# Both row normalisations moved from VectorE to ScalarE, routing steps that read PSUM, and a new order on all engines

## What was changed

The two normalisations become ScalarE activations with a scale and a bias; GpSimd forms the bias with one more small operation in each of them. In routing, the exponentials go to unused columns of the PSUM bank that holds the scores, and the two masked steps read an operand from PSUM; the last step becomes a tensor_scalar. The bank table and the lists of steps of SyncE, TensorE, ScalarE, GpSimd and VectorE are all reordered, in the first tiles, the loop and the last tiles. The matmuls are the same in number and shape. The diff is cut to its core; of the lists it shows the place of `row_norm` on ScalarE and the whole loop of GpSimd.

```diff
@@ -65,22 +65,22 @@
-    "pair": (3, 3, 3, 0, 1, 3, 2, 2, 0, 2, 2, 2, 0, 0, 3, 0,),
-    "out": (0, 0,),
...
+    "pair": (1, 0, 0, 1, 0, 2, 0, 3, 1, 0, 0, 1, 0, 3, 1, 0,),
+    "out": (0, 1,),
...
-        sc = sb("sc", [P, 4, EXPERTS])
+        sc = sb("sc", [P, 3, EXPERTS])
...
-                act.activation(sc[:, 3, :], sc[:, 0, :], ACT.Exp, bias=rt[:, 0:1],
+                act.activation(product("f", 1, tile)[:, ZB:ZB + EXPERTS], sc[:, 0, :], ACT.Exp, bias=rt[:, 0:1],
                                scale=lns[2][:, 15:16]).then_inc(ge_done, 1)
...
+            def q_norm(tile, h):
+                if h == 0:
+                    act.wait_ge(rstd_step[0], at(tile, 4, 4))
+                cols = slice(h * 512, (h + 1) * 512)
+                act.activation(xq[:, cols], xq[:, cols], ACT.Identity, bias=lns[0][:, 14:15],
+                               scale=lns[0][:, 15:16]).then_inc(xq_used, 1)
+
+            def row_norm(tile):
+                act.wait_ge(rstd_step[1], at(tile, 3, 3))
+                if at(tile, 2, 0) > 0:
+                    act.wait_ge(ut_done, at(tile, 2, 0))
+                act.activation(un[:, :], x1[:, :], ACT.Identity, bias=lns[1][:, 14:15],
+                               scale=lns[1][:, 15:16]).then_inc(u_ready, 1)
+
...
+                                   ALU.subtract).then_inc(kl_done, 1)
+
             def row_scale(j, tile):
 
-                st, step, steps = lns[j], rstd_step[j], 3 if j == 0 else 2
+                st, step, steps = lns[j], rstd_step[j], (4, 3, 2)[j]
                 pool.wait_ge(ln_step[j], at(tile, LN_STEPS, LN_STEPS))
                 pool.tensor_scalar(st[:, 14:15], st[:, 13:14], EPS, HEAD_DIM if j == 0 else 1.0,
                                    ALU.add, ALU.mult).then_inc(step, 1)
@@ -1032,12 +1063,13 @@
                 pool.tensor_tensor(st[:, 15:16], st[:, 14:15], minus_half[:, :], ALU.pow).then_inc(step, 1)
                 if j == 0:
                     pool.wait_ge(step, at(tile, steps, 2))
+                    pool.tensor_tensor(st[:, 14:15], st[:, 12:13], st[:, 15:16], ALU.mult).then_inc(step, 1)
+                    pool.wait_ge(step, at(tile, steps, 3))
                     pool.tensor_scalar(st[:, 15:16], st[:, 15:16], -1.0, None, ALU.mult).then_inc(step, 1)
-
-            def k_low(tile, b):
-                pool.wait_ge(kh_done, at(tile, BPT, b + 1))
-                pool.tensor_tensor(kt[:, b, 1, :, 0:2 * P], kr[:, :, :], kt[:, b, 0, :, 0:2 * P].bitcast(F32),
-                                   ALU.subtract).then_inc(kl_done, 1)
+                elif j == 1:
+                    pool.wait_ge(step, at(tile, steps, 2))
+                    pool.tensor_scalar(st[:, 14:15], st[:, 12:13], st[:, 15:16], -1.0,
+                                       ALU.mult, ALU.mult).then_inc(step, 1)
 
 ...
 
-            def q_norm(tile, h):
-                if h == 0:
-                    dve.wait_ge(rstd_step[0], at(tile, 3, 3))
-                cols = slice(h * 512, (h + 1) * 512)
-                dve.tensor_scalar(xq[:, cols], xq[:, cols],
-                                  lns[0][:, 12:13], lns[0][:, 15:16], ALU.subtract, ALU.mult).then_inc(xq_used, 1)
-
-            def row_norm(tile):
-                dve.wait_ge(rstd_step[1], at(tile, 2, 2))
-                if at(tile, 2, 0) > 0:
-                    dve.wait_ge(ut_done, at(tile, 2, 0))
-                dve.tensor_scalar(un[:, :], x1[:, :], lns[1][:, 12:13], lns[1][:, 15:16],
-                                  ALU.subtract, ALU.mult).then_inc(u_ready, 1)
-
             def normalisers(tile):
                 for b in range(BPT):
                     dve.wait_ge(den_moved[b], at(tile, 64, 64))
@@ -1483,11 +1501,11 @@
                     lambda: dve.match_replace(sc[:, 1, :], top[:, 0, :], sc[:, 0, :], -MAX_FLOAT),
                     lambda: dve.max(top[:, 1, :], sc[:, 1, :]),
                     lambda: dve.match_replace(sc[:, 2, :], top[:, 1, :], sc[:, 1, :], -MAX_FLOAT),
-                    lambda: dve.tensor_tensor(sc[:, 1, :], sc[:, 2, :], sc[:, 0, :], ALU.not_equal),
-                    lambda: dve.tensor_tensor_reduce(gate, sc[:, 1, :], sc[:, 3, :], 1.0, 0.0,
+                    lambda: dve.tensor_tensor(sc[:, 1, :], sc[:, 2, :], product("f", 1, tile)[:, BOTTLE - ZB:ZB], ALU.not_equal),
+                    lambda: dve.tensor_tensor_reduce(gate, sc[:, 1, :], product("f", 1, tile)[:, ZB:ZB + EXPERTS], 1.0, 0.0,
                                                      ALU.mult, ALU.add, rt[:, 1:2]),
                     lambda: dve.reciprocal(rt[:, 2:3], rt[:, 1:2]),
-                    lambda: dve.tensor_tensor(rt[:, 2:3], rt[:, 2:3], lns[2][:, 15:16], ALU.mult),
+                    lambda: dve.tensor_scalar(rt[:, 2:3], rt[:, 2:3], lns[2][:, 15:16], None, ALU.mult),
                 )[k]().then_inc(route, 1)
...
-                    u_high(it - 1, 1)
+                pair_copy(it, 6)
                 exp(it, 18)
-                pair_copy(it, 6)
+                if on(it - 1):
+                    row_norm(it - 1)
+                pair_copy(it, 7)
+                pair_copy(it, 8)
                 exp(it, 19)
...
+                k_low(it, 1)
+                q_low(it, 1)
+                if on(it - 1):
+                    last_shift(it - 1, 3)
+                k_low(it, 2)
+                if on(it - 2):
+                    row_scale(2, it - 2)
                 if on(it + 1):
                     row_scale(0, it + 1)
-                if on(it - 2):
-                    row_scale(2, it - 2)
-                if on(it + 1):
-                    k_low(it + 1, 0)
                 last_shift(it, 0)
+                k_low(it, 3)
                 if on(it - 1):
                     last_share(it - 1, 0)
                     residual(it - 1, 0)
                     last_share(it - 1, 1)
                     residual(it - 1, 1)
+                last_shift(it, 1)
+                if on(it - 1):
                     first_residual(it - 1, 0)
                     first_residual(it - 1, 1)
-                last_shift(it, 1)
-                if on(it + 1):
-                    k_low(it + 1, 1)
+                if on(it + 1):
+                    last_product(it + 1, 0)
+                    k_low(it + 1, 0)
                 if on(it - 1):
                     row_scale(1, it - 1)
                 if on(it + 1):
-                    last_product(it + 1, 0)
                     last_sum(it + 1, 0)
                     last_mask(it + 1, 0)
+                last_shift(it, 2)
+                if on(it + 1):
                     last_product(it + 1, 1)
-                    k_low(it + 1, 2)
-                last_shift(it, 2)
-                if on(it + 1):
                     last_sum(it + 1, 1)
                     last_mask(it + 1, 1)
                     q_low(it + 1, 0)
-                    k_low(it + 1, 3)
-                    q_low(it + 1, 1)
-                last_shift(it, 3)
...
-            move_den(29, 3); load_keys(31, 2); store_q(31); load_context(30, 1); load_context(30, 2)
-            load_context(30, 0); load_residual(30); load_last(31); move_q(31); load_keys(31, 3); load_context(30, 3)
-            move_den(30, 1); move_den(30, 0); store_last(31); turn_last(31); move_den(30, 2); store(28)
-            move_den(30, 3); load_context(31, 1); load_context(31, 2); load_context(31, 0); load_residual(31)
-            load_context(31, 3); move_den(31, 1); move_den(31, 0); move_den(31, 2); store(29); move_den(31, 3)
...
+            load_residual(30); load_context(31, 0); store(28); turn_last(31); load_context(30, 2); move_den(30, 2)
+            move_den(30, 3); move_den(31, 0); move_den(31, 1); store(29); load_context(31, 2); load_residual(31)
+            load_context(31, 1); move_den(31, 2); load_context(31, 3); move_den(31, 3); store(30); store(31)
...
-            expand(30, 0, 0, 2); u_chunk(31, 0); expand(30, 0, 2, 4); u_chunk(31, 1); convolve(31, 0, 0, 4)
-            convolve(31, 1, 0, 8); expand(30, 1, 0, 1); z_chunk(31, 0, 1); z_chunk(31, 1, 1); expand(30, 1, 1, 4)
-            experts(31, 1, 0, 8); experts(31, 0, 0, 8); gated_chunk(31); expand(31, 0, 0, 4); expand(31, 1, 0, 4)
...
+            out_chunk(31, 0); experts(30, 0, 3, 4); out_chunk(31, 1); experts(30, 0, 4, 8); gated_chunk(30)
+            expand(30, 0, 0, 4); expand(30, 1, 0, 2); u_chunk(31, 0); expand(30, 1, 2, 4); u_chunk(31, 1)
+            convolve(31, 0, 0, 4); convolve(31, 1, 0, 8); z_chunk(31, 0, 1); z_chunk(31, 1, 1); experts(31, 1, 0, 8)
+            experts(31, 0, 0, 8); gated_chunk(31); expand(31, 0, 0, 4); expand(31, 1, 0, 4)
...
```

More of the change, by code:

```diff
@@ L67 @@
 BANKS = {
-    "pair": (3, 3, 3, 0, 1, 3, 2, 2, 0, 2, 2, 2, 0, 0, 3, 0,),
-    "out": (0, 0,),
[L70 to L78, removed]
+    "pair": (1, 0, 0, 1, 0, 2, 0, 3, 1, 0, 0, 1, 0, 3, 1, 0,),
+    "out": (0, 1,),
+    "u": (3, 1,),
+    "z": (0, 3,),
+    "g": (1,),
+    "y": (2, 1,),
+    "f": (3, 2,),
+    "b": (1, 2,),
+    "o": (3, 2, 1, 1,),
+    "keys": (1,),
```

(160 more changed lines are left out.)

455 lines of the change are left out of this document (168 added, 287 removed).

## What the kernel has to compute

```python
def _layernorm(x, axis=-1, eps=1e-05):
    m = jnp.mean(x, axis=axis, keepdims=True)
    v = jnp.var(x, axis=axis, keepdims=True)
    return (x - m) / jnp.sqrt(v + eps)
...
# xattn: 32 heads of 32 in 8 groups, keys = values = ctx
scores = jnp.einsum('bsgrd,btgd->bgrst', xq, xk) / math.sqrt(HEAD_DIM) + mask
probs = jax.nn.softmax(scores.astype(jnp.float32), axis=-1)
out = jnp.einsum('bgrst,btgd->bsgrd', probs, xv)
...
# attn: a causal convolution of each row of 1,024 with K
y = jnp.fft.irfft(jnp.fft.rfft(u, n=n) * jnp.fft.rfft(K, n=n), n=n)[..., :L]
return y + D[0] * u
...
# ffn: 64 experts of rank 8, the best 16 are gated
scores = jnp.einsum('bsr,er->bse', jnp.einsum('bsd,rd->bsr', x, Wq_w), keys)
top_vals, top_idx = jax.lax.top_k(scores, TOP_K)
gate = jnp.sum(jax.nn.one_hot(top_idx, 64) * jax.nn.softmax(top_vals)[..., None], axis=-2)
out = jnp.einsum('bsn,on->bso', (z * gate), B_w) * SCALING
...
x = x + xattn(_layernorm(x), ctx, ctx, 0, mask)
x = x + attn(_layernorm(x), ...)
x = x + ffn(_layernorm(x), ...)
```

## Baseline

| | before |
|---|---|
| time, median of 3 | 1329.04 us (1326.31 to 1329.27) |
| profiled execution | 1327.04 us, span 1325.2 us |
| TensorE busy | 1254.0 us (95%) |
| VectorE busy | 1188.7 us (90%) |
| ScalarE busy | 1052.7 us (79%) |
| GpSimd busy | 825.3 us (62%) |
| 0 to 100 us: TensorE busy | 7.10 + 21.78 + 26.14 us |
| 1250 to 1325 us: TensorE busy | 35.83 + 28.47 us |

### Profiler output for the unedited kernel

How to read it: one execution, slowest core, us unless ns; L and a number is a source line. 1 busy time by engine, 2 the same in 40 slices (tenths; PEclk the granted TensorE clock), 3 DMA queues, 4 the chain that set the end, 5 groups by cost and what they waited for, 6 DMA issues and landing times.

```text
span 1325.2 us, 42088 instructions
## 1 busy us (share of the span) xinstructions
PE 1254.0 (95%) x13676; PEld 1072.6 (81%) x13676; DVE 1188.7 (90%) x3656; ACT 1052.7 (79%) x3233; POOL 825.3 (62%) x1195
## 2 busy tenths in 40 slices
PE   2678999999999999999999999999999999999987
PEld 1567888888888888888888888888888888888876
DVE  7889999999999999999999999999999999999753
ACT  3688888888888888888888888888888888888841
POOL 5456666766666676666667666666766666676420
PEclk9979999999999999999999999999999999999999
DMA  7654445545444554544455444445544444454200
GB/s 215 153 163 115 123 111 134 143 128 147 119 125 111 133 145 135 139 126 123 107 131 147 136 135 128 121 109 129 150 137 132 132 118 110 127 150 118 67 18 32
DMA packets 270939, 166.44 MB, mean 126 GB/s; under 512 B 195433, under 2 KB 253298, under 8 KB 270722
## 3 DMA queue, kind: packets, MB, share of 16 engines
q1 hardware_dynamic: 270722, 163.74, 45.5%
HBM read 128.50 MB, written 34.08 MB: 123 GB/s over the span
## 4 chain that ended last, share of the span: by engine, by line
PE 77%; DVE 10%; ACT 4%; issue 4%; POOL 2%; SPq 1%; DMA 1%; DVEq 0%; ACTq 0%; POOLq 0%
PE ps_p L566 23%; PE ps_p L637 16%; PE ps_p L665 14%; PE ps_p L652 11%; PE ps_p L598 7%; PE ps_s L578 6%; ACT pr L826 3%; DVE ms L1363 2%; DVE sc L1487 2%; DVE x L1449 2%; DVE sc L1486 1%; POOL lastp L1063 1%; ACT ots L778 1%; SPq L384 1%; DVE x L1218 0%
## 5 line engine op out<-in xcount | busy, mean ns | idle before, releaser
L826 ACT ACTIVATE pr<-ms,negmax 128x256 f32<-128x256 f32 x1024 | 514.0, 505 | 29.7 <-DVE negmax L1363 29.7
L1363 DVE CUSTOM_DVE_ANT_0 ms<-ps_s,neg_mask,last 128x256 f32<-128x256 f32 x1024 | 460.0, 472 | 32.6 <-PE ps_s L578 32.6
L778 ACT ACTIVATE pts<-ps_p 128x512 f32<-128x512 f32 x512 | 296.3, 595 | 85.3 <-PE ps_p L566 85.1
L566 PE MATMUL ps_p<-ident,pr 128*128 128x128 f32 x2048 | 304.0, 278 | 10.7 <-ACT pts L778 2.9
L566 PEld LDWEIGHTS ps_p<-ident,pr 128*128 128x128 f32 x2048 | 235.0, 141 | 48.5 <-issue 20.2
L826 ACT ACTIVATION_READ_ACCUMULATOR pr<-ms,negmax 128x1 f32 x1024 | 200.4, 196 | 0.0
L1039 POOL TENSOR_TENSOR kt<-kr,kt 128x512 fp32r<-128x512 f32 x128 | 165.6, 1293 | 17.2 <-ACT kt L778 17.0
L652 PE MATMUL ps_p<-wa_hi,ut_hi 128*128 128x288 f32 x512 | 167.1, 326 | 0.5 <-ACT pts L778 0.4
L1063 POOL TENSOR_TENSOR lastp<-lastp 128x256 f32<-128x256 f32 (+4 forms) x320 | 139.6, 436 | 22.5
L652 PE MATMUL ps_p<-wa_hi,ut_lo 128*128 128x288 f32 x512 | 150.9, 295 | 0.0
L652 PE MATMUL ps_p<-wa_lo,ut_hi 128*128 128x288 f32 x512 | 150.6, 294 | 0.0
(11 more groups left out here) (138 smaller groups left out, 2792.4 us busy)
## 6 DMA issues: line engine op xcount, KB each, us to landing
kx<-in_ctx SPq DMA_DIRECT2D x512, 64.0 KB, 2.5
cx<-in_ctx SPq DMA_DIRECT2D x128, 256.0 KB, 4.1
xq<-in_x SPq DMA_DIRECT2D x32, 512.0 KB, 4.1
turn_q<-xq SPq DMA_DIRECT2D x32, 512.0 KB, 3.6
qx<-turn_q SPq DMA_DIRECT2D x128, 128.0 KB, 3.2
xr<-in_x SPq DMA_DIRECT2D x32, 512.0 KB, 3.8
out_x<-tmp SPq DMA_DIRECT2D x32, 512.0 KB, 2.7
dn<-den SPq DMA_DIRECT2D x512, 2.0 KB, 2.0
```

The source lines that it names most:

```text
L566: mm = pe.transpose(into[:, j * P:(j + 1) * P], source, ident[:, :])
L778: return act.activation(out, in_, ACT.Copy, scale=scale)
L826: act.activation(pr[:, b % 2, g, :], ms[:, n % MS, :], ACT.Exp, bias=negmax[:, n % MS:n % MS + 1], scale=-1.0, accum_out=den[:, b, g:g + 1 ...
L1363: dve.tensor_tensor_reduce(ms[:, n % MS, :], ps_s[:, g % GPH, g // GPH * SW:(g // GPH + 1) * SW], neg_mask[:, 0:SW], 1.0, last[:, it % 2, ...
```

## A guess before measuring

The prediction took TensorE to bound the steady part, with some 13 us of idle time to win back. From 1329 us it took 6 for out_half's waits and 3 for the first and last tiles: 1320 us, range 1308 to 1335.

## On the chip

Change in run time: -1.6%.

| | before | after |
|---|---|---|
| time, median | 1328.42 us (1326.31 to 1329.27, 4 runs) | 1306.99 us (1301.54 to 1309.6, 4 runs) |
| ratio to before | | 0.9836, 95% interval 0.9802 to 0.987 |
| profiled execution | 1327.04 us, span 1325.2 us | 1306.38 us, span 1304.6 us |

The change makes the kernel 21.4 us faster.

What follows compares the result with a forecast made beforehand.

Steps and rivals of the forecast that it cites:

- TensorE bounds the steady part, and only its idle time can be won back, some 13 us.: From 100 to 1,250 us, TensorE's idle time is 1.1%, some 13 us, the most an unchanged matmul count can win back.
- The wait for out_half goes, 6 us off.: Steady part: most of TensorE's 8.5 us in 28 waits for VectorE's out_half should go, 6 us off.
- VectorE's load falls from 93% to 81%, and this lets the wait go.: Steady part: VectorE gives up at least 4.5 us of a tile of about 39 us, falling from 93% to about 81%.
- The most loaded helper falls from 93% to 90%.: Steady part: ScalarE gains 2.5 us a tile, 84% to 90%, becoming the most loaded helper in place of VectorE at 93%.
- 3 us from the first and last tiles.: Outside the steady part: new lists, earlier expansion ahead of tile 29's store and shorter normalisations, 3 us off, 8 either way.
- The way to the other side: ScalarE waits 4 to 5 us a tile for the bias.: row_norm behind exp 18 waits for GpSimd's bias; ScalarE reaches 100%, 0.5 us a tile, 1344 us; chance of slower 0.22.

## Review

### Why the prediction was wrong in size and right in direction

The main cause of the 21 us is that TensorE no longer stalls in each tile behind `out_half`, the two VectorE steps that read the attention output from PSUM and so release its bank. TensorE's listed waits for it fell from 8.5 us in 28 waits to 1.5 us in 3. `out_half` was late because, close ahead of each half, a routing step with two SBUF inputs was held on VectorE until an operation of GpSimd had ended. With the routing steps alone changed in the old kernel, a tile went from 38.57 to 37.62 us and the kernel from 1328.2 to 1299.6 us. In that comparison the stalls were 0.75 us a tile behind `out_half` and 0.15 us behind the row normalisation, 0.94 us with some smaller ones: three times the 0.30 us a tile that the profile listed. The forecast was 1320 us, 1308 to 1335; the 1307.0 us measured lie just under it.

- *TensorE bounds the steady part, and only its idle time can be won back, some 13 us.* The first half was right, the second is the step that failed. From 100 us on, about 12,050 matmuls took 1,100 us before and 1,080 us after; TensorE's idle time fell by 10.2 us and its busy time by another 9.8 us. A matmul of the experts starts 0.13 us behind the one before but counts as busy for 0.29 us, so up to 0.16 us of each stall hid in busy time (0.59 us between two starts showed 0.30 us of idle time), and the two stalls around the row transposes (0.09 and 0.06 us) hid altogether. The Trainium skill, page "Perfetto Trace Analysis", section "Identifying the Most-Contended Engine", says that matmul busy time is not a good measure of how close one is to the limit. The trace agrees: 593.34 of 600 us were busy, which leaves 1.1%, and 2.2% of a tile's time went with the change (38.57 to 37.73 us).
- *The wait for out_half goes, 6 us off.* The right wait, mis-sized: its 6 us were taken out of the 8.5 us that the listed waits showed. The two places where TensorE waited for it cost 0.46 and 0.29 us a tile, 21 us over 28 tiles, and the row normalisation another 0.15 us a tile.
- *VectorE's load falls from 93% to 81%, and this lets the wait go.* The load fell to 83% (500.61 of 600 us), but load was not the lever. With only the routing steps changed VectorE was still busy 542.02 of 600 us, 90%, and the wait was gone. What counted were the two routing steps close ahead of the two halves, the masked sum of 1,038 ns and the last step of 998 ns before, which took 216 and 209 ns after. In the old kernel, in every tile, the first ended 0.08 us behind an operation of GpSimd (206.2 and 206.13 us in one tile) and the second 0.02 us behind the next one (208.18 and 208.17). Reading PSUM, the first took 0.22 us beside the same GpSimd operation. With both steps in their old form in the new lists, where no GpSimd operation runs beside them, they took 215 and 154 ns. The Trainium skill, page "SBUF — State Buffer", section "Who interferes with whom", says that a VectorE instruction with two SBUF inputs contends with a GpSimd instruction that reads SBUF, and one with at most one SBUF input, outside the 2-port modes, does not. The trace agrees: 1,038 ns with both inputs in SBUF beside a GpSimd operation, 0.22 us with one of them in PSUM.
- *The most loaded helper falls from 93% to 90%.* ScalarE went to 544.19 of 600 us, 91%, close to the forecast, in part by luck: a query half took 810 ns where 628 were assumed (a row took 1,247 against 1,256), yet ScalarE's busy time rose by only some 2 us a tile (32.3 to 34.2, from its shares and the tile times), not 2.5, and the tile became shorter. Moving the normalisations off VectorE gained nothing that could be measured: with the normalisations put back on VectorE in the new lists the kernel took 1304.96 us, ratio 0.9852, against 0.9836 with them on ScalarE, and the intervals overlap.
- *3 us from the first and last tiles.* Nothing came: 0.2 us more ahead of tile 0's gated transposes, 0.5 us less behind tile 28's.
- *The way to the other side: ScalarE waits 4 to 5 us a tile for the bias.* It did not happen after: the bias cost ScalarE one wait of 2.9 us in the whole execution. A near relative did in the old lists, where the same operations on ScalarE, with the new routing steps, took 1361.28 us: there ScalarE's results came late to TensorE, 23.8 us for the output copies and 21.2 us for the normalised rows.

What the new lists and the bank table did: with the old operations they took 1313.44 us. The usual tile then already took the 37.73 us of after, and in it the two slow steps had no GpSimd operation beside them, but 13 of 28 tiles were late, by 16 us in all. Either relief of VectorE, the routing steps or the normalisations, removed most of that (about 1305 us with either). So three changes attack one stall, and their gains don't add: 29 us for routing alone, 15 for the lists alone, 21 for all. The new lists are even 0.11 us a tile longer than the old ones without the stall (37.73 against 37.62), and their late tiles cost more (3.5 us against 1.3); which entry of them costs that was not isolated, and the new lists were not run with the old bank table.

Trading banks without bringing `out_half` forward gave nothing (1330.04 us, ratio 1.0014): the stall moved from the second output group to the next user of the bank.

### What to carry to other kernels

Measure the engine that bounds a kernel by the time between starts of equal instructions, not by its idle time: a gap that comes in every tile, 0.42 us where 0.13 is usual, is a stall even if the row shows no idle time. When an engine waits for a release, look at the instructions just ahead of the releasing one, and whether their duration is their own or ends together with an operation of another engine. Try the smallest part of a large change alone: here three routing steps gave at least as much as the whole with its new lists.

### What the runs showed of the hardware

- VectorE's small operations with two SBUF inputs vary by a factor of up to six and a half with what GpSimd does beside them: the 128x1 product took 998 ns ahead of the second `out_half` in the old lists and 154 ns in the new ones, in the same form. The 128x64 masked sum took 0.91 to 0.94 us in the nine tiles in which a GpSimd operation ran beside it and 0.21 to 0.22 us in the other 19, in one and the same execution (new lists, routing steps put back on SBUF). The rewritten tensor_scalar takes 202 to 215 ns wherever it stands, also beside a GpSimd operation: on its own it is the slower form, and it is only steadier.
- The normalisations on VectorE, with one SBUF tensor as input, vary too: 1,658 ns for a row and 998 ns for a query half in the old lists, 825 and 682 ns in the new. The 998 is a mean of two kinds: 0.53 us for a half with no GpSimd operation beside it (27 of 56), 1.45 us or more for 28 of the 29 with one.
- On ScalarE, 128x512 from SBUF takes 628 ns as a copy and 810 ns as an Identity with a bias and a scale from SBUF; for 128x1024 the latter takes 1,247 ns, from which an estimate of 0.37 us follows for the part that does not grow with the size (2 x 810 - 1,247).
- A tile in the steady part repeats very closely: 27 of 28 tiles lie within 0.05 us of 38.57 us before, and 23 of 28 within 0.01 us of 37.73 us after.
